# Two attention layers on eight cores: the second layer's softmax statistics taken per group of four key tiles

## The edit

The statistics are taken per group of tiles: 22 groups, of 1, 1, 2, then sixteen times 4, then 2, 1, 1 tiles. VectorE takes one minimum, one sum and one reciprocal a group. GpSimd takes the differences of the maxima, multiplies factors and sums, makes the weights, and weighs the values of all tiles of a group for three chunks in one operation. The last group keeps the old way. Kept exponentials have six places instead of three (four of them in the space of the query and key projections). Pieces of a group start six slots after its end, one in every second slot, and in every slot in the last four tiles. A flush comes at the head of a tile, four tiles after its own group ended.

```diff
-    P_RING, X_RING = 3, 2
+    P_EARLY, P_LATE = 2, 4
+    P_RING = P_EARLY + P_LATE
...
-    FILL_AT = ((1, 5), (1, 8), (2, 1), (2, 3))
-    FLUSH_AT = 7
+    GT1 = 4
+    GROUPS = [range(0, 1), range(1, 2), range(2, 4)] + [range(t, t + GT1) for t in range(GT1, T - GT1, GT1)]
+    GROUPS += [range(T - 4, T - 2), range(T - 2, T - 1), range(T - 1, T)]
...
+    FLUSHES = [range(t, t + GT1) for t in range(0, T, GT1)]
+    FLUSH_AT = {min(tiles.stop + GT1, T - 2): i for i, tiles in enumerate(FLUSHES[:-1])}
+    READY = 6
+    FILL_AFTER, at = {}, 0
+    for t in range(T - 1):
+        ready = GROUPS[GROUP_OF[t]].stop * NJ + READY
+        for piece in range(len(PIECES)):
+            at = max(at + (2 if ready < (T - 4) * NJ else 1), ready)
+            if at < T * NJ:
+                FILL_AFTER[divmod(at, NJ)] = (t, piece)
...
@@ ScalarE
-                nc.scalar.activation(st[:, EE:EE + NJ], st[:, NM:NM + NJ], ACT.Exp,
-                                     bias=st[:, MIN:MIN + 1], scale=-1.0).then_inc(m_exp, 1)
+            def factors(i):
+                act.wait_ge(m_diff, i + 1)
+                f = factor[:, i % 2, 0:len(GROUPS[i]), :]
+                nc.scalar.activation(f, f, ACT.Exp).then_inc(m_exp, 1)
...
-                if t and j == 0:
-                    factors(t - 1)
+                if t and j == 0 and n == 0:
+                    factors(GROUP_OF[t] - 1)
@@ VectorE
-                nc.vector.tensor_tensor_reduce(out=st[:, ES:ES + NJ], in0=st[:, EE:EE + NJ], in1=st[:, SS:SS + NJ],
+            def group_min(i):
+                nc.vector.tensor_reduce(least[:, i % 2, 0:n], negm[:, i % 2, 0:n, :], AX.X, ALU.min).then_inc(m_min, 1)
+            def invert(i):
+                nc.vector.reciprocal(inv[:, i % 2, 0:n], tile_sum[:, i % 2, 0:n]).then_inc(m_inv, 1)
+            def inverse(i):
+                dve.wait_ge(m_scaled, i + 1)
+                nc.vector.tensor_reduce(tile_sum[:, i % 2, 0:n], scaled[:, i % 2, 0:n, :], AX.X, ALU.add).then_inc(m_sum, 1)
+                invert(i)
...
-                if j == NJ - 1:
-                    nc.vector.tensor_reduce(st[:, MIN:MIN + 1], st[:, NM:NM + NJ], AX.X, ALU.min).then_inc(m_min, 1)
-                if t and j == 1:
-                    inverse(t - 1)
+                if j == NJ - 1 and t == GROUPS[GROUP_OF[t]].stop - 1:
+                    group_min(GROUP_OF[t])
+                if t and j == 1 and n == 0:
+                    inverse(GROUP_OF[t] - 1)
@@ GpSimd
+            def differences(i):
+                pool.wait_ge(m_min, i + 1)
+                nc.gpsimd.tensor_tensor(factor[:, s, 0:n, :], least[:, s, 0:n].unsqueeze(2).broadcast_to((128, n, NJ)),
+                                        negm[:, s, 0:n, :], ALU.subtract).then_inc(m_diff, 1)
+            def scale_sums(i):
+                pool.wait_ge(m_exp, i + 1)
+                pool.wait_ge(t_exp, GROUPS[i].stop * NJ)
+                nc.gpsimd.tensor_tensor(scaled[:, s, 0:n, :], factor[:, s, 0:n, :], ssum[:, s, 0:n, :], ALU.mult)\
+                    .then_inc(m_scaled, 1)
+            def weigh_v(i):
+                pool.wait_ge(m_inv, i + 1)
+                nc.gpsimd.tensor_tensor(weight[:, 0:n, :], factor[:, s, 0:n, 0:OWN_CHUNKS],
+                                        inv[:, s, 0:n].unsqueeze(2).broadcast_to((128, n, OWN_CHUNKS)), ALU.mult)\
+                    .then_inc(m_weight, 1)
+                pool.wait_ge(m_weight, i + 1)
+                nc.gpsimd.tensor_tensor(
+                    vw[:, at:at + n, :, :],
+                    vT[:, tiles.start * C:tiles.stop * C].rearrange("p (t d) -> p t d", d=C).unsqueeze(2)
+                    .broadcast_to((128, n, OWN_CHUNKS, C)),
+                    weight[:, 0:n, :].unsqueeze(3).broadcast_to((128, n, OWN_CHUNKS, C)), ALU.mult).then_inc(vw_done, 1)
...
+                if t and t == GROUPS[i].start:
+                    differences(i - 1)
+                    scale_sums(i - 1)
+                    weigh_v(i - 1)
```

More of the change, by code:

```diff
@@ L98, in attention_kernel @@
     JW = 2 * BANK
-    P_RING, X_RING = 3, 2
-    GROUP = 4
-    KEPT = 2 * GROUP
+    X_RING = 2
+    P_EARLY, P_LATE = 2, 4
+    P_RING = P_EARLY + P_LATE
+    KEPT = 8
     PIECES = [(k, c) for k in range(OWN_BLOCKS) for c in range(2)]
-    FILL_AT = ((1, 5), (1, 8), (2, 1), (2, 3))
     PW1 = BANK // 2
-    FLUSH_AT = 7
     BUFFERS = 3
+    GT1 = 4
+    GROUPS = [range(0, 1), range(1, 2), range(2, 4)] + [range(t, t + GT1) for t in range(GT1, T - GT1, GT1)]
+    GROUPS += [range(T - 4, T - 2), range(T - 2, T - 1), range(T - 1, T)]
+    NG = len(GROUPS)
+    GROUP_OF = {t: i for i, tiles in enumerate(GROUPS) for t in tiles}
+    assert T % GT1 == 0 and KEPT % GT1 == 0
+    FLUSHES = [range(t, t + GT1) for t in range(0, T, GT1)]
+    NF = len(FLUSHES)
+    FLUSH_OF = {t: i for i, tiles in enumerate(FLUSHES) for t in tiles}
+    FLUSH_AT = {min(tiles.stop + GT1, T - 2): i for i, tiles in enumerate(FLUSHES[:-1])}
[7 more added lines that the diff above has]
+                FILL_AFTER[divmod(at, NJ)] = (t, piece)
     SLOTS = []
-    for t in range(T + 1):
-        for j in range(NJ if t < T else 0):
+    for t in range(T):
+        if t in FLUSH_AT:
+            SLOTS.append(("flush", FLUSH_AT[t], 0))
+        for j in range(NJ):
             SLOTS.append(("scores", t, j))
[L114 to L117, removed]
+    SLOTS.append(("flush", NF - 1, 0))
     ctx = ExitStack()
@@ L152, in attention_kernel @@
         with ExitStack() as l1:
-            qk_hi = sb("qk_hi", [128, QK_BANKS, QW], F32R, l1)
-            qk = sb("qk", [128, H], F32R, l1)
             vT = sb("vT", [128, T * C], F32, l1)
-            p1 = sb("p1", [128, P_RING, 2, JW], F32, l1)
+            p1_early = sb("p1_early", [128, P_EARLY, 2, JW], F32, l1)
             p1_third = sb("p1_third", [128, X_RING, JW], F32, l1)
@@ L159, in attention_kernel @@
             vw = sb("vw", [128, KEPT, OWN_CHUNKS, C], F32, l1)
-            stat = sb("stat", [128, 2, 4 * NJ + 3], F32, l1)
+            negm = sb("negm", [128, 2, GT1, NJ], F32, l1)
+            ssum = sb("ssum", [128, 2, GT1, NJ], F32, l1)
+            factor = sb("factor", [128, 2, GT1, NJ], F32, l1)
+            scaled = sb("scaled", [128, 2, GT1, NJ], F32, l1)
+            least = sb("least", [128, 2, GT1], F32, l1)
+            tile_sum = sb("tile_sum", [128, 2, GT1], F32, l1)
+            inv = sb("inv", [128, 2, GT1], F32, l1)
+            weight = sb("weight", [128, GT1, OWN_CHUNKS], F32, l1)
+            with ExitStack() as change:
+                qk_hi = sb("qk_hi", [128, QK_BANKS, QW], F32R, change)
+                qk = sb("qk", [128, H], F32R, change)
+            with ExitStack() as steady:
+                p1_late = sb("p1_late", [128, P_LATE, 2, JW], F32, steady)
         ps = ctx.enter_context(nc.psum_tensor("ps", [128, 8, BANK], F32))
@@ L179, in attention_kernel @@
         t_mm, t_max, t_exp = sem("t_mm"), sem("t_max"), sem("t_exp")
-        m_min, m_exp, m_sum, m_inv, vw_done = (sem(n) for n in ("m_min", "m_exp", "m_sum", "m_inv", "vw_done"))
+        m_min, m_diff, m_exp, m_scaled = (sem(n) for n in ("m_min", "m_diff", "m_exp", "m_scaled"))
+        m_sum, m_inv, m_weight, vw_done = (sem(n) for n in ("m_sum", "m_inv", "m_weight", "vw_done"))
         extra_kept, fill_mm, flush_mm, flush_added, own_added = (sem(n) for n in ("extra_kept", "fill_mm", "flush_mm", "flush_added", "own_added"))
@@ L257, in count, with place, p1 @@
             return sum(s[0] == kind for s in SLOTS[:r + 1])
-        NM, SS, EE, ES, MIN, SUM, INV = 0, NJ, 2 * NJ, 3 * NJ, 4 * NJ, 4 * NJ + 1, 4 * NJ + 2
+        def place(t):
+            return GROUP_OF[t] % 2, t - GROUPS[GROUP_OF[t]].start
+        def p1(t):
+            return p1_early[:, t % P_RING] if t % P_RING < P_EARLY else p1_late[:, t % P_RING - P_EARLY]
         block = ctx.enter_context(nc.Block())
@@ L299, in _ @@
             parts = [(k * BANK, (k + 1) * BANK, own_added, k + 1) for k in range(OWN_BLOCKS)]
-            parts += [(OWN_BLOCKS * BANK, OWN, flush_added, T // GROUP)]
+            parts += [(OWN_BLOCKS * BANK, OWN, flush_added, NF)]
             for at, end, done, n in parts:
@@ L499, in fill @@
                 if piece == 0:
-                    pe.wait_ge(*((vw_done, t + 1) if t < T - 1 else (last_vw_done, 1)))
+                    pe.wait_ge(*((vw_done, GROUP_OF[t] + 1) if t < T - 1 else (last_vw_done, 1)))
                 for h in range(2):
                     mm = nc.tensor.matmul(ps[C * h:C * h + C, 6 + k, c * PW1:(c + 1) * PW1], vw[:, t % KEPT, h, :],
-                                          p1[:, t % P_RING, h, k * BANK + c * PW1:k * BANK + (c + 1) * PW1],
+                                          p1(t)[:, h, k * BANK + c * PW1:k * BANK + (c + 1) * PW1],
                                           start=(t == 0 and c == 0), stop=(t == T - 1), skip_group_check=True)
@@ L514, in _ @@
                 if kind == "flush":
[L515 to L521, removed]
```

(135 more changed lines are left out.)

## What the kernel has to compute

```python
def layer0(x):
    theta, phi, g = Wt @ x + bt, Wp @ x + bp, Wg @ x + bg       # 32 channels
    att = softmax(einsum('bcn,bcm->bnm', theta, phi), axis=-1)
    return Wo @ einsum('bnm,bcm->bcn', att, g) + bo + x

def layer1(x):
    q, k, v = Wq @ x + bq, Wk @ x + bk, Wv @ x + bv             # 8, 8 and 64 channels
    attn = softmax(einsum('bdn,bdm->bnm', q, k), axis=-2)
    return einsum('bcm,bnm->bcn', v, attn) + x
```

## The kernel as it stood

| what | value |
|---|---|
| time, median of 3 runs | 1970.91 us (1968.26 to 2088.91) |
| the profiled execution: its own time, its span | 1966.43 us, 1964.6 us (slowest of 8 cores; 1962.2 to 1964.6) |
| TensorE, matmul busy | 1781.1 us (91%) |
| VectorE busy | 1888.2 us (96%) |
| ScalarE busy | 1741.3 us (89%) |
| GpSimd busy | 228.9 us (12%) |
| 1400 to 1800 us (last stage): TensorE, VectorE, ScalarE, GpSimd busy of 400 us | 324.99, 391.70, 383.37, 56.57 us |
| TensorE's granted clock there | 1.00 |

### Its profile

One profiled execution on the slowest core, in us unless ns is written; L12 is line 12 of the kernel. 1 busy time (PEld: TensorE's weight loads), 2 busy tenths in 40 slices (PEclk: granted clock), 3 DMA queues, 4 the chain that ended last, 5 costly groups with the idle time before them and its releaser, 6 DMA issues.

```text
span 1964.6 us, 27510 instructions; the slowest of 8 cores (1962.2 to 1964.6 us)
## 1 busy us (share of the span) xinstructions
PE 1781.1 (91%) x10236; PEld 892.3 (45%) x10236; DVE 1888.2 (96%) x2181; ACT 1741.3 (89%) x2261; POOL 228.9 (12%) x369
## 2 busy tenths in 40 slices
PE   7999999989999999999999997888888888888887
PEld 3666666654444444444444453333333333333333
DVE  7999999999999999999999989999999999999998
ACT  5888888978888888888888869999999999999998
POOL 6111111130000000000000012111111111111111
PEclk8999999999999999999999999999999999999999
DMA  2000000000000000000000020000000000000000
GB/s 59 1 1 1 1 1 1 1 1 2 1 1 1 1 1 1 2 1 1 1 1 1 1 49 1 1 1 1 1 1 1 1 1 0 1 1 1 0 1 13
DMA packets 2655, 7.69 MB, mean 4 GB/s; under 512 B 424, under 2 KB 696, under 8 KB 2456
## 3 DMA queue, kind: packets, MB, share of 16 engines
q1 hardware_dynamic: 2520, 5.93, 1.2%
HBM read 2.90 MB, written 0.59 MB: 2 GB/s over the span
## 4 chain that ended last, share of the span: by engine, by line
DVE 30%; PE 13%; ACT 5%; issue 4%; DVEq 0%; ACTq 0%
DVE stat L754 28%; PE ps L382 5%; PE ps L391 5%; ACT ps L664 4%; ACT p_third L664 1%; PE ps L481 1%; DVE stat L786 1%; DVE stat L792 1%; DVE stat L828 1%; DVE z_sb L723 1%; PE ps L526 0%; PE ps L396 0%; ACT p L611 0%; PE ps L466 0%; PE ps L423 0%
## 5 line engine op out<-in xcount | busy, mean ns | idle before, releaser
L754 DVE TENSOR_REDUCE stat<-ps 128x1 f32<-128x1024 f32 x648 | 747.1, 1215 | 11.1 <-PE ps L481 10.9
L611 ACT ACTIVATE p<-ps 128x1536 f32<-128x1536 f32 x432 | 604.6, 1451 | 96.5 <-PE ps L382 90.5
L742 DVE TENSOR_TENSOR psum_p<-p,psum_p 128x1536 f32<-128x1536 f32 (+1 forms) x426 | 661.7, 1617 | 21.0 <-ACT p L611 19.1
L481 PE MATMUL ps<-psd,th 128*128 128x512 f32 x1296 | 470.7, 447 | 140.9 <-ACT ps L664 64.0
L664 ACT ACTIVATE ps<-ps,stat 128x1024 f32<-128x1024 f32 x432 | 470.2, 1088 | 17.3 <-DVE stat L754 17.2
L711 DVE CUSTOM_DVE_ANT_1 absd<-ps,absd 128x920 f32<-128x920 f32 (+1 forms) x360 | 381.7, 1115 | 11.9 <-PE ps L331 10.5
L382 PE MATMUL ps<-th,ph 128*128 128x512 f32 x1296 | 375.2, 422 | 4.5 <-ACT p L611 3.0
L331 PE MATMUL ps<-psd,th 128*128 128x460 f32 (+1 forms) x1440 | 377.1, 400 | 1.5 <-DVE part L711 0.7
L481 PEld LDWEIGHTS ps<-psd,th 128*128 128x128 f32 x1296 | 195.0, 188 | 397.8 <-ACT ps L664 229.6
L569 ACT ACTIVATE absd<-ps 128x920 f32<-128x920 f32 (+1 forms) x360 | 322.7, 940 | 26.3 <-PE ps L331 11.5
L391 PE MATMUL ps<-p,gT 128*32 128x384 f32 x3456 | 335.3, 494 | 2.8 <-ACT z_sb L596 2.0
(11 more groups left out here) (86 smaller groups left out, 647.7 us busy)
## 6 DMA issues: line engine op xcount, KB each, us to landing
x_sb<-x SPq DMA_DIRECT2D x9, 256.0 KB, 7.1
psd<-qk SPq DMA_DIRECT2D x6, 192.0 KB, 2.9
th<-qk SPq DMA_DIRECT2D x1, 576.0 KB, 6.7
w<-wpack SPq DMA_DIRECT2D x1, 531.0 KB, 3.8
out<-x_sb SPq DMA_DIRECT2D x2, 256.0 KB, 2.1
th<-qk SPq DMA_DIRECT2D x1, 384.0 KB, 4.6
th<-qk SPq DMA_DIRECT2D x1, 192.0 KB, 3.5
th<-nmT SPq DMA_DIRECT2D x6, 12.0 KB
```

The lines of the kernel that those rows point to most:

```text
L481: mm = nc.tensor.matmul(buffer(r)[:, c, :], th[:, t * 128:(t + 1) * 128], psd[:, at:at + BANK], start=True, stop=True)
L611: nc.scalar.activation(p0[:, g % P_SLOTS, :], unit(g).rearrange("p a n -> p (a n)"), ACT.Exp)\
L742: nc.vector.tensor_tensor(total, mine, total, ALU.add).then_inc(p_summed, 1)
L754: nc.vector.tensor_reduce(stat[:, t % 2, NM + j:NM + j + 1], buffer(r).rearrange("p a n -> p (a n)"), AX.X, ALU.max, negate=True).then_inc ...
```

## Forecast, written ahead of the run

VectorE was taken to bound the last stage. Statistics per group save 23 us, the crowded last four tiles lose some 3 us, together 20 us less: 1949 us predicted, between 1941 and 1962.

## Timing with the edit

New time over old: 1.0108, so slower.

The changed kernel takes 1992.43 us (median of 4 runs, 1983.77 to 2004.76) where the kernel before took 1969.91 us: the ratio is 1.0108, 95% interval 1.0057 to 1.0158. It is about 1% slower, and a fall to 1949 us had been forecast. In some executions of these kernels the cores of one die or of both show a lower clock and the time is some per cent longer (the kernel before: up to 2088.91 us); ratios and intervals here leave those out.

What follows compares the result with a forecast made beforehand.

Steps and rivals of the forecast that it cites:

- VectorE sets the pace: Last stage: VectorE's chunk maxima follow without a gap, 1.133 us each, and bound the stage; nine are 10.20 of 10.66 us.
- 50 sets of statistics at 0.46 us are worth 23 us: VectorE, last stage: a group's minimum, sum and reciprocal cost what a tile's did, so 50 sets fewer save 23 us.
- the sum of 20 us: Whole kernel: 23 us saved on VectorE's statistics against some 3 us lost in the last four tiles.
- ScalarE can follow: Last stage: nine of ScalarE's 1.11 us intervals are 10.0 us, under VectorE's new 10.3 us a tile.
- GpSimd's work is off the path: Last stage: 768 elements should take GpSimd 1.7 us, while VectorE has two maxima before it needs the scaled sums.
- Some 3 us are lost at the end: Last four tiles: 27 pieces in nearly every slot, scores with a piece taking 1.25 us against 1.133, some 3 us lost.
- The maxima and the flushes remain: Last stage: VectorE's maxima and the 18 flushes stay as they were, so nothing was counted for them.
- The way to the other side: Sixth slot of the next group: TensorE waits for late weighted values, about 2 us in each of 16 groups, 1980 us.

## Review

### Why the prediction was wrong

**The main cause.** The kernel became 1% slower because TensorE's clock falls to half at the heads of the groups. It falls there because the change took the pieces (TensorE's matmuls of weighted values with kept exponentials, which lag behind the scores) out of the slots where TensorE waits longest for ScalarE to free a score buffer. Before, four pieces lay evenly in every tile, TensorE waited up to 0.60 us for such a buffer, and from 1400 to 1800 us the clock was 1.00. The change puts a group's 16 pieces in every second slot, so they are through in 31 slots of 36, and then six chunks' scores follow one another without a piece between them, just where the group's statistics and a flush come. On the slowest core TensorE waited 0.90, 0.46 and 0.68 us in such a head and was busy 4.64 of 6.5 us, the clock then went from 2.4 to 1.2 GHz for most of 6.8 us, and the group took 44.37 us; a group without a fall took 42.20, and four tiles before 43.65.

The runs show what each of the two, pieces and waits, does. With nothing changed but the pieces spread evenly, flush and statistics still at the head, the clock stayed up in 118 of 120 steady groups and the kernel took 1953.0 us, 0.9904 of the time before. With two pieces of zero weights added to each head, so with more work, it took 1954.95 us, 0.9892 of it. With the flush moved to the middle of a group it took 1973.82 us: the clock went on falling, less often. The kernel before, its own statistics kept and its pieces bunched, had its clock fall to 0.82 of full speed over the steady stretch and took 2092.55 us. And 15 chunks in a row without a piece, but without statistics or flush, left the clock at 1.00 on all eight cores, with TensorE busy 4.60 of 7 us and waiting 0.40 us a chunk. So the falls come where a stretch without pieces and the longer waits meet. A wait of 0.90 us amid pieces was not measured: pieces shorten the waits that they are set in, and with them spread evenly the longest from 1400 to 1800 us was 0.40 us.

The Trainium skill, on the page "TensorE: Matmul & The Clock Gate", section "A second HAM failure mode: psum-queue depth-cycling", says that TensorE, when it waits briefly but often between groups of matmuls as it cycles through PSUM, can swing between the two clock levels. This trace agrees as far as the group heads go: the waits ahead of the fall were each for a PSUM buffer, and the longest was 0.90 us. Waits of 0.40 us before nearly every one of 15 chunks brought no fall.

**Point by point.**

- *VectorE sets the pace, and 50 sets of statistics at 0.46 us are worth 23 us.* Right. A group's three small operations take 0.18 to 0.19 us each, and four tiles fall from 43.65 to 42.20 us. Over tiles 8 to 68, which hold 45 of the 50 sets, the kernel with evenly spread pieces takes 631.3 to 632.7 us where the kernel before took some 654.8, so 22 to 23 us less. (Taken off the 1970.91 us of the table, the sum of 20 us gives 1951 us and not 1949; nothing hangs on these 2 us.)
- *ScalarE can follow, and GpSimd's work is off the path.* Right. The product of 768 elements was estimated at 1.7 us and took 1.47 us; the weights are ready before the first piece that needs them.
- *Some 3 us are lost at the end, where nearly every slot has a piece.* About right as far as the pieces go: from tile 68 on the kernel with evenly spread pieces takes 54.0 to 54.8 us, against 51.7 to 52.8 us before. In the changed kernel it is 57.0 us on seven of the eight cores; the clock falls there too.
- *The maxima and the flushes remain, so nothing is counted for them.* This step failed. It took a chunk's cost for fixed at the rows of the kernel before, all of them at full clock. It looked at the pieces only in the last four tiles and at TensorE's waits only for late weights, so the sum had no term for what the clock does where the change leaves a group's head without pieces. On the slowest core that term was 2.17 us (44.37 less 42.20) in each of 15 groups, 33 us: more than the 23 us that the statistics gave back.
- *The way to the other side: GpSimd's chain late, 1980 us.* The time was near, the mechanism was not there. TensorE did wait at the group heads, but for score buffers that ScalarE had to free, and a group with those waits and no fall of the clock took 42.20 us, as forecast. That 1980 us lie close to the 1992.43 us measured is chance.

Without the fall of the clock the forecast of the time would have stood: 1949 us, between 1941 and 1962, was predicted, and 1953.0 and 1954.95 us were measured in the two kernels that keep the clock up.

What stays open is why the clock falls at some group heads and not at others of the same program. On the slowest core it fell in all 15 groups, on the fastest in 9, with the same work in each. It is not mere scatter: on seven of the eight cores, once a group has taken 44.4 us, all later ones up to tile 68 do. This is most of what spreads the cores over 31 us, where before they lay within 2.4 us; some 8 of the 31 us are the late start of the slowest core. The four runs spread over 21 us; only one of them has a trace, so for the others the cause is inferred from their clocks (0.947 to 0.978 over the run).

### What to carry to other kernels

When a change moves work of TensorE about, look at what is left for it in each stretch, not at its sum: here a few microseconds in which thin work met longer waits halved its clock, and the loss landed on VectorE, the engine that sets the pace. Lagging products are useful filling, so spread them evenly over the slots, across the group boundary too, and above all let some lie where TensorE waits longest. Cores that drift apart in a program that is the same on all of them, at clocks that drift with them, were the sign here.

### What the runs showed of the hardware that was not expected

Matmuls that add nothing made the kernel faster: 15 times two pieces of zero weights took the clock from 0.92 to 1.00 over the steady stretch of the profiled cores, and the time from 1.0108 to 0.9892 of the kernel before. No long pause was needed for a fall, either: TensorE's longest wait ahead of it was 0.90 us. And how busy TensorE is over some microseconds does not tell: busy 4.64 of 6.5 us with waits of 0.90, 0.46 and 0.68 us its clock fell, busy 4.60 of 7 us with even waits of 0.40 us it did not.
